# A transformer block on one core: first qkv unit in plain fp32, weights in long runs, weight splits in another order

**Profiler page.** The page is one execution under the profiler, slowest core; times in us unless marked ns, Lnnn a source line. Parts: engine busy times, 40 slices in busy tenths (PEclk is TensorE's granted clock), DMA queues, the critical chain, the costliest instruction groups (busy, mean ns, idle before and its releaser), DMA issues.

```text
span 1706.6 us, 35579 instructions
## 1 busy us (share of the span) xinstructions
PE 1679.8 (98%) x11672; PEld 1533.8 (90%) x11672; DVE 1139.2 (67%) x2722; ACT 956.0 (56%) x2165; POOL 507.9 (30%) x743
## 2 busy tenths in 40 slices
PE   6999999999999999999999999999999999999998
PEld 3799999999999999989998888888888999999998
DVE  5788888888888888888733433422347766676676
ACT  4777777777777777777854444443434333333332
POOL 1355555655556555555001211111000000000000
PEclk9999999999999999999999999999999999999999
DMA  9501011110111101112646766767357666667665
GB/s 273 149 29 56 34 49 55 55 55 34 49 55 55 55 29 54 63 57 71 226 156 226 246 229 235 248 224 237 138 185 231 207 219 207 202 217 215 204 210 180
DMA packets 111443, 244.04 MB, mean 143 GB/s; under 512 B 12160, under 2 KB 27276, under 8 KB 111376
## 3 DMA queue, kind: packets, MB, share of 16 engines
q1 hardware_dynamic: 111376, 243.17, 44.1%
HBM read 157.97 MB, written 85.16 MB: 142 GB/s over the span
## 4 chain that ended last, share of the span: by engine, by line
PE 94%; DVE 2%; ACT 1%; DMA 1%; issue 1%; SPq 1%; ACTq 0%; DVEq 0%
PE acc L1599 26%; PE acc L1815 22%; PE q_ps L673 20%; PE y_ps L736 7%; PE pt_ps L703 3%; PE ts_ps L693 3%; PE ts_ps L685 2%; PE tk_ps L685 2%; PE o_ps L709 2%; PE y_ps L653 1%; DMA ada<-ada_b_dram 1%; PE y_ps L610 1%; PE o_ps L711 1%; PE y_ps L723 1%; PE acc L1753 1%
## 5 line engine op out<-in xcount | busy, mean ns | idle before, releaser
L1334 POOL TENSOR_TENSOR rpow<-ssg,minus_half 128x8 f32<-128x8 f32 x128 | 222.4, 1738 | 316.4 <-DVE ssg L1228 316.4
L1815 PE MATMUL acc<-w_hi,a_hi 128*128 128x288 f32 x987 | 293.3, 297 | 1.0 <-DVE a_lo L1953 1.0
L1815 PE MATMUL acc<-w_lo,a_hi 128*128 128x288 f32 x987 | 290.3, 294 | 0.0
L1815 PE MATMUL acc<-w_hi,a_lo 128*128 128x288 f32 x987 | 290.1, 294 | 0.0
L1869 ACT ACTIVATE a_hi<-a_lo_raw 128x896 fp32r<-128x896 f32 x144 | 137.0, 953 | 217.5 <-PE acc L1815 215.5
L1621 ACT ACTIVATE g<-acc,fc_b 128x512 f32<-128x512 f32 (+1 forms) x162 | 102.0, 639 | 230.8 <-PE acc L1599 227.9
L921 ACT ACTIVATE pr<-ts_ps,neg_max 128x128 f32<-128x128 f32 x512 | 145.6, 368 | 96.1 <-DVE neg_max L1181 96.0
L1815 PEld LDWEIGHTS acc<-w_hi,a_hi 128*128 128x128 f32 x987 | 185.5, 188 | 4.5 <-DVE u L1960 3.1
L1815 PEld LDWEIGHTS acc<-w_lo,a_hi 128*128 128x128 f32 x987 | 185.8, 188 | 0.0
L1815 PEld LDWEIGHTS acc<-w_hi,a_lo 128*128 128x128 f32 x987 | 185.7, 188 | 0.0
L1631 DVE TENSOR_TENSOR g<-g 128x256 f32<-128x256 f32 (+1 forms) x81 | 31.9, 394 | 222.8 <-ACT g L1621 222.8
(11 more groups left out here) (210 smaller groups left out, 3962.0 us busy)
## 6 DMA issues: line engine op xcount, KB each, us to landing
a_lo_raw<-gelu_sums SPq DMA_DIRECT2D x144, 384.0 KB, 3.2
gelu_sums<-g SPq DMA_DIRECT2D x63, 768.0 KB, 4.0
xin<-x_dram SPq DMA_DIRECT2D x32, 288.0 KB, 2.9
xres<-x_dram SPq DMA_DIRECT2D x32, 288.0 KB, 3.1
gate<-gate_msa_rows SPq DMA_DIRECT2D x32, 288.0 KB, 4.0
x_after_attention<-x SPq DMA_DIRECT2D x32, 288.0 KB, 2.1
row<-x_after_attention SPq DMA_DIRECT2D x32, 288.0 KB, 4.3
bias<-gated_fc_bias_rows SPq DMA_DIRECT2D x32, 288.0 KB, 4.6
```

The source lines that it names most:

```text
L1334: nc.gpsimd.tensor_tensor(rpow[:, :], ssg[:, :], minus_half[:, :], ALU.pow).then_inc(qk_pow, 1)
L1815: ins = nc.tensor.matmul(acc[:, bank, 0:NH], a[:, s, :], w[:, s, :], start=(k == 0 and j == 0), stop=(k == MP - 1 and j == 2))
```

**Starting point.**

- median of 3 runs: 1710.12 us
- profiled execution, its own time: 1708.42 us
- its span: 1706.6 us
- TensorE (PE) busy: 1679.8 us (98%)
- VectorE (DVE) busy: 1139.2 us (67%)
- ScalarE (ACT) busy: 956.0 us (56%)
- chain that ended last: PE 94%, DVE 2%, ACT 1%, DMA 1%
- us 0 to 10: PE busy, granted TensorE clock, DMA: 3.54 us, 1.00, 209 GB/s
- us 20 to 30: 4.41 us, 0.66, 309 GB/s
- us 30 to 40: 9.14 us, 1.00, 311 GB/s
- us 40 to 50: 9.36 us, 1.00, 306 GB/s
- us 70 to 80: 8.68 us, 1.00, 6 GB/s
- us 80 to 90: 10.00 us, 1.00, 85 GB/s

**Computes.**

```python
mod = silu(c) @ ada_w.T + ada_b
shift_msa, scale_msa, gate_msa, shift_mlp, scale_mlp, gate_mlp = split(mod, 6, axis=-1)
gate_msa, gate_mlp = tanh(gate_msa), tanh(gate_mlp)
h = modulate(rmsnorm(x, g1, D), scale_msa, shift_msa)
q, k, v = heads_of(h @ qkv_w.T + qkv_b)
q, k = rmsnorm(q, qg, 36) * 36 ** -0.5, rmsnorm(k, kg, 36)
o = softmax(q @ k.T) @ v
x = x + gate_msa[:, None, :] * (o @ proj_w.T + proj_b)
h2 = modulate(rmsnorm(x, g2, D), scale_mlp, shift_mlp)
x = x + gate_mlp[:, None, :] * (gelu(h2 @ fc1_w.T + fc1_b) @ fc2_w.T + fc2_b)
```

**Modification.**

- The host lays out the weights of ada, qkv and proj so that a partition's values of one load lie in one run in DRAM (1152 or 1728 floats and more, where it was rows of 288 or 432); the ada bias rides with its tail, and the four gains come in one load. The third ada half is issued ahead of x, and halves 4 and 5 ahead of x[1] and of the second group.
- PE runs 14 matmuls on zeros ahead of the first modulation and 4 behind the first transposes of x.
- Unit 0 of element 0 is computed in plain fp32 from the raw weights and the unsplit h (5 matmuls, `qkv_whole`), with the tail of h written to o by VectorE. It no longer waits for a split.
- The weight groups are split in the order 1, 2, 3, 0, 4, 5. A unit's first passes wait for the high part alone, the next for the low part, the rest for the tails. Group 0 is split in slot 3 of element 0.
- The bias has no split of its own any more: each step splits its columns of it. Part 3 of the modulation and its tanh stand behind unit 2 instead of unit 1.

```diff
@@ -57,9 +57,12 @@
 EPS2 = 1e-24
-def build(nc, x, cond_t, g1, g2, qkv_wt, qkv_b, qg, kg, proj_wt, proj_b,
+IDLE = (14, 4)
+WHOLE = 1
+SPLIT_ORDER = (1, 2, 3, 0, 4, 5)
+def build(nc, x, cond_w, cond_tail, gain_rows, qkv_w, qkv_tail, qkv_b, proj_w, proj_tail, proj_b,
           fc1_w, fc1_tail, fc1_bt, fc2_w, fc2_b, ada_wt, ada_b, out):
@@ -501,34 +519,28 @@
                         sp.wait_ge(ada_done, j - ADA_BUFS + 1)
-                    c0 = PARTS[i] * D + (j % 2) * NH
-                    cols, landed = slice(c0, c0 + NH), ada_in[j % ADA_BUFS]
+                    q, landed = 2 * PARTS[i] + j % 2, ada_in[j % ADA_BUFS]
                     dst = ada[:, j % ADA_BUFS, :, :]
-                    sp.dma_start(dst[:, 0:KF, :], ada_wt[0:KF * P, cols].rearrange("(k p) n -> p k n", p=P)
-                                 ).then_inc(landed, 16)
-                    sp.dma_start(dst[0:TAIL, KF, :], ada_wt[KF * P:D, cols]).then_inc(landed, 16)
-                    sp.dma_start(dst[TAIL:TAIL + 1, KF, :], ada_b[:, cols]).then_inc(landed, 16)
-            sp.dma_start(condt[:, 0:KF, :], cond_t[0:KF * P, :].rearrange("(k p) n -> p k n", p=P)
-                         ).then_inc(cond_in, 16)
-            sp.dma_start(condt[0:TAIL, KF, :], cond_t[KF * P:D, :]).then_inc(cond_in, 16)
-            load_ada(0, 1)
+                    sp.dma_start(dst[:, 0:KF, :].rearrange("p k n -> p (k n)"), ada_wt[q]).then_inc(landed, 16)
+                    sp.dma_start(dst[0:TAIL + 1, KF, :], ada_b[q]).then_inc(landed, 16)
+            sp.dma_start(condt[:, 0:KF, :].rearrange("p k b -> p (k b)"), cond_w).then_inc(cond_in, 16)
+            sp.dma_start(condt[0:TAIL, KF, :], cond_tail).then_inc(cond_in, 16)
+            load_ada(0, 1, 2)
             sp.dma_start(xin[:, :], x[0]).then_inc(x_in, 16)
-            load_ada(2)
-            for i, g in enumerate((g1, g2, qg, kg)):
-                sp.dma_start(gains[:, i:i + 1], g.partition_broadcast(P)).then_inc(gains_in, 16)
-            sp.dma_start(fc2_b_rows, fc2_b.partition_broadcast(B)).then_inc(fc2_b_in, 16)
+            sp.dma_start(gains[:, :], gain_rows).then_inc(gains_in, 16)
             sp.wait_ge(bias_zeroed, 2)
...
             load_w(0)
+            sp.dma_start(fc2_b_rows, fc2_b.partition_broadcast(B)).then_inc(fc2_b_in, 16)
+            load_ada(4, 5)
             sp.wait_ge(x_scaled, 1)
...
             load_w(1)
-            load_ada(4, 5)
             load_w(2)
+            load_ada(6, 7)
             load_w(3)
-            load_ada(6, 7)
             load_w(4)
@@ -621,6 +633,14 @@
+            def keep_busy(count):
+                for _ in range(count):
+                    nc.tensor.matmul(o_ps[:, :], qs[:, 0:T], qs[:, :], start=True, stop=True)
+            pe.wait_ge(idle_ready, 1)
+            keep_busy(IDLE[0])
             pe.wait_ge(silu_made, 1)
@@ -654,9 +674,9 @@
             x_transposed(0)
+            keep_busy(IDLE[1])
             pe.wait_ge(ident_r_made, 1)
             pe.wait_ge(constants, 1)
-            pe.wait_ge(bias_split, 1)
@@ -665,15 +685,31 @@
-            def qkv(g, parity, first, last_):
+            def qkv(g, parity, first, last_, early):
                 for n in range(first, last_):
                     hi, w, k = passes[n]
+                    if early == 0 and n == 0:
+                        pe.wait_ge(w_main_hi, nth(g))
+                    if early == 0 and n == KF:
+                        pe.wait_ge(w_main_split, nth(g))
+                    if early == 0 and n == 2 * KF or early == 1 and n == 0:
+                        pe.wait_ge(w_split, nth(g))
                     a = h_hi[:, parity, :] if hi else h_lo
-                    mov = w[:, g * GC:(g + 1) * GC] if k == KF else w[:, k, g * GC:(g + 1) * GC]
+                    mov = w[:, g * GC:(g + 1) * GC] if k == KF else w[:, g, k, :]
                     ins = nc.tensor.matmul(q_ps[:, g % 2, 0:GC], a[:, k * P:(k + 1) * P], mov,
...
                     ins.then_inc(qkv_done, 1)
+            def qkv_whole(g):
+                cols = slice(g * GC, (g + 1) * GC)
+                pe.wait_ge(w_in[g], 64)
+                for k in range(KF):
+                    nc.tensor.matmul(q_ps[:, g % 2, 0:GC], h[:, k * P:(k + 1) * P], wq_raw[:, g, k, :],
+                                     start=(k == 0), stop=False)
+                nc.tensor.matmul(q_ps[:, g % 2, 0:GC], o[0:TAIL + 1, 0:T], wq_y_raw[0:TAIL + 1, cols],
+                                 start=False, stop=True).then_inc(qkv_done, 1)
@@ -744,13 +780,16 @@
                 three = (early > 0 or g >= 3) and (run or g <= 2)
-                if run:
-                    if g == 0:
+                whole = early == 0 and g < WHOLE
+                if whole:
+                    qkv_whole(g)
+                elif run:
+                    if g == (WHOLE if early == 0 else 0):
                         pe.wait_ge(h_hi_made, b + 1)
...
                         pe.wait_ge(v_left, u - 1)
-                    qkv(g, parity, 0, BEFORE_SCORES[g])
+                    qkv(g, parity, 0, BEFORE_SCORES[g], early)
                 if not run and g < 2:
@@ -759,11 +798,11 @@
                     coef_part(2 + g)
-                if run:
-                    qkv(g, parity, BEFORE_SCORES[g], 9)
-                    if g == 0:
+                if run and not whole:
+                    qkv(g, parity, BEFORE_SCORES[g], 9, early)
+                    if g == (WHOLE if early == 0 else 0):
                         pe.wait_ge(h_split, b + 1)
-                    qkv(g, parity, 9, 14)
+                    qkv(g, parity, 9, 14, early)
                 if three:
@@ -773,7 +812,7 @@
                         ada_part(2, y_ps)
-                    if g == 1:
+                    if g == 2:
                         pe.wait_ge(tanh_done, 1)
@@ -804,11 +842,12 @@
                 for g in range(G):
-                    if early == 0:
-                        pe.wait_ge(w_split, g + 1)
                     slot(b, g, early, parity)
             pe.wait_ge(coef_made, 2)
+            pe.wait_ge(h_made, KT)
+            pe.wait_ge(whole_tail, 1)
+            pe.wait_ge(bias_in[0], 32)
             run_batches(pe, batch)
@@ -828,26 +867,28 @@
             def w_hi(n):
-                _, c0, cols, (raw, x_raw, y_raw), (hi, _, x_, y_) = steps[n]
+                w_hi_main(n)
+                w_hi_tails(n)
+            def w_hi_main(n):
+                _, c0, cols, (raw, _, _), (hi, _, _, _) = steps[n]
                 act.wait_ge(w_in[n], 64)
-                if n == 0:
-                    act.wait_ge(bias_split, 1)
-                elif n >= 2:
-                    act.wait_ge(w_split, n - 1)
                 c = slice(c0, c0 + cols)
-                nc.scalar.activation(hi[:, :, c], raw[:, :, c], ACT.Copy)
-                nc.scalar.activation(aside[64:128, (n % 2) * GC:(n % 2) * GC + cols], x_raw[64:128, c], ACT.Copy)
+                nc.scalar.activation(hi, raw, ACT.Copy).then_inc(w_main_hi, 1)
+            def w_hi_tails(n):
+                _, c0, cols, (_, x_raw, y_raw), (_, _, x_, y_) = steps[n]
+                if n in (0, G):
+                    act.wait_ge(bias_in[n // G], 32)
+                if nth(n) > 2:
+                    act.wait_ge(w_split, nth(n) - 2)
+                c = slice(c0, c0 + cols)
+                nc.scalar.activation(aside_x(n)[64:128, :], x_raw[64:128, c], ACT.Copy)
+                nc.scalar.activation(aside_b(n)[96:128, :], y_raw[96:128, c], ACT.Copy)
                 nc.scalar.activation(x_[0:64, c], x_raw[0:64, c], ACT.Copy)
-                nc.scalar.activation(y_[0:64, c], y_raw[0:64, c], ACT.Copy).then_inc(w_hi_done, 1)
-            def bias_hi(i):
-                _, cols, y_raw, y_ = biases[i]
-                act.wait_ge(bias_in[i], 32)
-                at = slice(2 * GC, 2 * GC + cols) if i else slice(0, cols)
-                nc.scalar.activation(aside[96:128, at], y_raw[96:128, :], ACT.Copy)
-                nc.scalar.activation(y_[64:96, :], y_raw[64:96, :], ACT.Copy).then_inc(bias_hi_done, 1)
+                nc.scalar.activation(y_[0:96, c], y_raw[0:96, c], ACT.Copy).then_inc(w_hi_done, 1)
@@ -906,14 +947,11 @@
             square_x(0)
-            bias_hi(0)
-            w_hi(0)
             act.wait_ge(x_t, 1)
...
             h_hi_of(0, 0)
-            w_hi(1)
@@ -940,6 +978,8 @@
                     nc.scalar.activation(stacked(2), stacked(0), ACT.Copy).then_inc(qk_dup, 1)
+                if early == 0 and g == 1:
+                    w_hi(2)
                 if run:
@@ -951,11 +991,13 @@
-                if early == 0 and g != 2:
-                    w_hi((2, 3, None, 4)[g])
-                if early == 1 and g == 0:
-                    w_hi(5)
-                    bias_hi(1)
+                if early == 0:
+                    for n in ((1,), (), (3,), (0,))[g]:
+                        w_hi(n)
+                    if g == 2:
+                        tanh_of(3, 1)
+                if early == 1 and g < 2:
```

(115 more changed lines are left out.)

**Predicted.** The prediction took the program's start as the bound, TensorE waiting for weight loads and splits. Gains and losses, 6 - 2 - 3 = 1 us, became about 2 us with faster loads: 1708.0 us, range 1703.5 to 1712.5.

**After the run.** Run time stayed within half a per cent, up by 0.44%.

The changed kernel takes 1718.85 us (median of 6 runs, 1717.80 to 1721.42) against 1710.88 us (median of 6 runs, 1708.94 to 1712.80) for the kernel before. The ratio is 1.0044, 95% interval 1.0031 to 1.0057: slower, by 8.0 us in the medians. The profiled execution has a span of 1716.1 us, where it was 1706.6 us.

What follows compares the result with a forecast made beforehand.

Steps and rivals of the forecast that it cites:

- Unit 0 ends 6 us earlier: Start of the program: without waiting for a split, unit 0 ends near 25.3 us instead of 31.19, about 6 us earlier.
- A new wait of about 3 us for group 0: After part 4 of the modulation: TensorE waits about 3 us for group 0, split behind that part's row.
- About 2 us of waits in units 1 to 3: Units 1 to 3: loading and splitting the second and third groups, uncovered by part 3, costs about 2 us.
- Faster loads from longer runs, about 1 us: Weight loads: somewhat faster from longer runs, taking the net gain from 1 us to about 2 us.
- The strongest way to a slower time: Slots 1 to 3: ScalarE and VectorE lag, TensorE waits 3 us more, clock falls; 1714 us; slower by over 0.2%: 0.13.

**Why the time went up where no change to speak of was forecast.**

The prediction was 1708.0 us, from 1703.5 to 1712.5 us, and the time is 1718.85 us: it gave the wrong side and too low a top, and missed by 10.8 us. Its steps:

- **Unit 0 ends 6 us earlier: right.** It was to end near 25.3 us and ended at 24.58 us, 6.6 us earlier than before: 2.0 us ahead of the transposes, where the first modulation took 5.06 instead of 6.55 us, 4.0 us in the wait for unit 0, 0.6 us in the unit. The five fp32 matmuls took 3.8 us at the full clock, where 3.7 us were forecast.
- **A new wait of about 3 us for group 0, whose split stands behind the row of part 4: right in mechanism, too small in price.** The wait was 3.02 us. What the sum left out is the clock behind it: the granted clock was 0.52 in the next 3.5 us, and unit 0 of element 1 took 5.4 us where it took 3.9 us. (This price isn't fixed: with part 3 of the modulation behind unit 1 again, the same wait of 3.03 us was followed by passes at the full clock.) With the subtraction of group 0 moved ahead of that row, and nothing else, the kernel took 1713.67 us, and its trace was 4.1 us ahead of the change by part 5. These 5.2 of the 8.0 us are the main cause of the measured outcome: one split, needed at once by TensorE, stood behind a piece that waits for TensorE.
- **About 2 us of waits in units 1 to 3: this term failed most, and with it the sum.** The reasons were right (loads, and splits that part 3 no longer covers), but the 2 us were worked out from nothing, and had no slow passes in them. From the end of unit 0 to the start of unit 3 TensorE needed 28.2 us, where it had needed 20.05 us: 8.1 us were given back. Waits are 5.5 us now (2.08 for the second group, 0.77, 0.87 and 0.96 in unit 2, 0.82 for a tanh) against 1.5 us before; the half clock after them takes most of the other four, since units 1 and 2, without those waits, took 4.8 and 5.4 us where they took 3.0 and 3.5 us. The loads set the first wait: the second group's copy began when it landed, at 29.9 us, and by 30 us the DMA engines had moved 8.07 MB, against 7.71 MB before. So the fp32 unit let TensorE arrive earlier at data that did not come earlier; the second group, issued behind two more halves of the modulation and x[1], came over 4 us later (its copy had begun at 25.61 us without a wait). Loading it ahead of those halves moved the 2.08 us to the modulation behind unit 0; the trace was then 2.2 us ahead of the change at part 4, lost that behind the wait for group 0, and the kernel took 1717.86 us. From unit 2 on it is mainly the splits themselves: with part 3 of the modulation put back behind unit 1 the waits went from unit 2 to unit 3, where ScalarE had waited for no load, and the time stayed at 1718.85 us.
- **Faster loads from longer runs, about 1 us: not seen.** With unit 0 in three parts, the splits and part 3 in their old places, and the new loads kept, the kernel took 1711.55 us, ratio 1.0006 (0.9995 to 1.0016). In that trace the copy of the fourth group (group 3) even waited 2.13 us for its load, where it had not waited before.
- **Left out: the second half of the projection's weights.** Its split in the second slot of element 1 holds back the score operands on ScalarE, and TensorE waits 1.71 us more. With both halves of the projection split a slot earlier, where they were before, that wait is gone, and one of 1.00 us (0.21 us with part 3 also at its old place) comes in unit 0 of element 1. In the times it isn't resolved: with the split of group 0 early, 1712.52 us with these splits at their old places against 1713.67 us.
- **The strongest way to a slower time** was named rightly (splits fall behind, the clock falls) and priced at 1714 us, 5 us too low, as it had the clock fall once; in the changed kernel the granted clock was 0.67 from 31.7 to 36.8 us, 0.77 from 38.0 to 45.3 us and 0.52 from 65.7 to 69.2 us.

The account adds up in the traces: -6.6 + 8.1 + 3.2 (the wait for group 0, up to unit 0 of element 1) + 1.5 (the clock behind it) + 1.7 = 7.9 us, the difference at the transposes of x[2]. The spans differ by 9.5 us; another 0.8 us up to the transposes of x[31] and 0.8 us behind them are not explained (the figures are rounded). They are seen in one trace of each kernel, and the medians differ by 8.0 us.

With the split of group 0 early, part 3 and the projection's splits at their old places, and the fp32 unit kept, the kernel took 1711.74 us against 1711.08 us before: even then the early end of unit 0 brought nothing that can be measured. In that trace TensorE was 4.3 us ahead of the kernel before at the transposes of x[1] and 1.2 us behind it at part 4; the waits for the split of group 3 and a granted clock of 0.63 in unit 3 had taken it. What stays open is whether, with fewer bytes or less splitting ahead of unit 3, they would; that wasn't tried.

**What to carry to other kernels.**

A head start of the busiest engine is worth only what its next inputs allow: before counting it, follow the next three or four units and ask which load, copy and subtraction each needs and when it can begin. On an engine that works in program order, a piece that somebody waits for must not stand behind one that itself waits for that somebody; here the swap of two neighbouring lines was worth 5.2 us. A TensorE wait of 2 or 3 us should be priced as a range: behind the three waits of 3.0 us here the same work (unit 0 to unit 1 of element 1) took 0, 1.5 and 4.2 us longer than in the kernel before.

**What the runs showed of the hardware.**

Runs of 4.6 or 6.9 KB in DRAM (1152 or 1728 floats) where there had been 1.2 or 1.7 KB did not raise the rate: the DMA engines, busy in both, moved 306 GB/s at a busy share of 1.03 in the stretch from 20 to 30 us, and 309 GB/s at 1.07 before, though the execution's packets fell from 111443 to 103667. The Trainium skill ("DMA: Bandwidth & Descriptors", section "Specifications") puts the smallest transfer for line rate at 512 B, which both layouts exceed; the traces agree.

The same wait of 3.0 us, for the same split, was followed by slow stretches of very different length: in the change the granted clock was 0.86 over the 11.8 us that followed, with the second group loaded first 0.65 over 13.5 us, and with part 3 of the modulation behind unit 1 again 1.00 over 11.8 us. The same work, from unit 0 to unit 1 of element 1, took 11.8, 14.5 and 10.3 us. Behind the 14 matmuls on zeros, which took 4.82 us, the first modulation took 5.06 us instead of 6.55 us; that was not tried by itself.
